# Adding an attention mask with TensorE instead of VectorE, in an eight-core two-layer transformer kernel

## The chip, the cores and the metric

The kernel runs on the eight cores of one Trainium2 chip. Every core works on four of the 32 sequences and reads its own inputs; nothing is exchanged between the cores. The time is in microseconds on the device, of the slowest core. Engines go by the names of the profile: PE is TensorE (matrix products), DVE is VectorE, ACT is ScalarE, POOL is GpSimd, SP issues most transfers.

## What is computed

Two layers, each of an attention and a feed-forward part with a residual. The change lies in the second attention. Cut to what matters:

```python
def _L1_xattn_ref(q, kv, seg_id, ...):          # H=16 heads, HD=128, R=64, LOOKBACK=8, NEG=-1e30
    kv_c = kv @ W_kvc                           # latent keys and values
    q_c = q @ W_dq                              # latent queries
    ...
    scale = 1.0 / np.sqrt(HD + R)
    scores = (einsum('bhqd,bkhd->bhqk', q_nope, k_nope) + einsum('bhqr,bkr->bhqk', q_rope, k_rope)) * scale
    k_ids = jnp.arange(lk)[None, None, :]
    qs = seg_id[:, :, None]
    good = (k_ids <= qs) & (k_ids >= qs - LOOKBACK)
    scores = jnp.where(good[:, None, :, :], scores, NEG)
    attn = softmax(scores, axis=-1)
    out = einsum('bhqk,bkhd->bqhd', attn, v).reshape(b, lq, H * HD)
    return out @ W_o
...
x = x + _L1_xattn_ref(layernorm(x), ctx_2048, itok_BxS_0_1023, ...)
x = x + _L1_ffn_ref(layernorm(x), L1_ffn_w_gate_up, L1_ffn_w_proj)
```

The last feed-forward part rounds its weights to three levels in groups of 64 and then multiplies with them.

## The kernel before

The code is written engine by engine: each stage is a block in which every engine has its own list of instructions, in the order in which the code issues them, and semaphores between them. A block ends when all engines have ended. The change touches the last block, l1_attention_ffn, and two helpers that get its mask ready.

A core holds 4 sequences (BO = 4) of 64 positions (S = 64), 256 rows in all, as two tiles of 128 rows. A score bank is a PSUM bank of 128 partitions by 512 columns for one sequence b: partitions are two times 64 queries (even heads on partitions 0 to 63, odd heads on 64 to 127, called r = 0 and 1), columns are 8 pairs of heads by 64 keys. Four banks, `ps_s[0..3]`, hold the scores of the four sequences; the last two share their banks (`ps_q`) with other things.

For one sequence the chain is: `score_latent(b)` (two products per sequence, one for each r, 96 rows deep, 512 columns), `score(b)` (16 small products, one for each head, adding the rotary part into the same bank), `shift(b)` on VectorE (scale and add the mask, take the maximum of each head, subtract it), `exp(b)` on ScalarE, `divide(b)` on VectorE (sum, reciprocal, and for b = 2 and 3 the multiplication), for b = 0 and 1 the multiplication on GpSimd (L1779), then `turn_probs`, `move_probs`, `weigh`, `move_out` and `project`, on TensorE and ScalarE alternately.

TensorE's order in the block: rotate 0 to 3 (L1793), score_latent 0 and 1 (L1799), score 0 and 1 (L1807), rotate 4 to 7, score_latent 2 and 3, score 2 and 3, turn_probs 0 and 1 (L1819), weigh 0 and 1, turn_groups(2), project(0), turn_probs 2 and 3, weigh 2 and 3, turn_groups(3), project(1) in two parts with turn_x(0) between, then gate_up (L1849), turn_h (L1859), turn_groups(4) and (5) (L726) and project_h (L1866) of the feed-forward part.

VectorE's order at the start: rope(0) to rope(3) (L1656, each reads what one rotate has made) with sums and scales of weight groups between, shift(0), rope(4), shift(1), rope(5), divide(0), rope(6), rope(7), divide(1), shift(2), shift(3), divide(2), divide(3). A shift is L1662, L1664 and L1665; a divide is L1669, L1670 and L1675. Two instructions of VectorE that depend on each other have a semaphore between them (`link`).

GpSimd's order: the rest of weight group 2, the rounding of group 3, then the multiplications of probabilities 0 and 1 (they wait for divide(0) and divide(1)), then `detour(3)` (L710 and L711), and the groups 4 and 5 whole (L688, L689, L690, L697, L710, L711). TensorE's turn_groups(n) waits for the last instruction of group n; turn_groups(5) stands ahead of the last gate_up.

The mask itself, of 128 partitions by 4 by 64, is made by GpSimd in the block of the first attention (`L1Prepare.mask`, L826 to L834): 0 where a key may be seen and -1e30 elsewhere.

Of the kernel before, what the change touches and what calls it, by code (L numbers as in the profile page):

```python
# [13 lines left out]
ACT = mybir.ActivationFunctionType  # L14
ALU = mybir.AluOpType
AX = mybir.AxisListType
F32 = mybir.dt.float32
BF16 = mybir.dt.bfloat16
# [6 lines left out]
P = 128  # L25
B, S, D = 32, 64, 256
BO = B // CORES
# [10 lines left out]
H1, HD1 = 16, 128  # L38
KVC, QC, ROPE = 64, 96, 64
LOOKBACK = 8  # L40
NEG = -1e30
# [7 lines left out]
def need(eng, sem, n):  # L49

    if n > 0:
        eng.wait_ge(sem, n)
# [76 lines left out]
def flat(ap):  # L129

    names = " ".join("abcde"[: len(ap.shape) - 1])
    return ap if len(ap.shape) == 2 else ap.rearrange(f"p {names} -> p ({names})")
# [517 lines left out]
HP = H1 // 2  # L650
# [90 lines left out]
def l1_begin(k):  # L741

    k.g_w = k.sb_later("g_w", [P, NR, NGR, GROUP], BF16)
    k.g_scale = k.sb_later("g_scale", [P, NR, NGR], BF16)
    k.g_inv = k.sb_later("g_inv", [P, NR, NGR])
    k.g_q8 = k.sb_later("g_q8", [P, NGR, GROUP], I8)
    k.g_hat = k.sb_later("g_hat", [P, NGR, GROUP], BF16)
    k.w_dq = k.sb_later("w_dq", [P, KB, QC])
    k.wqr = k.sb_later("wqr", [QC, H1, 2 * ROPE])
    k.wvo = k.sb_later("wvo", [P, HP, D])  # L750
    k.q_tab = k.sb_later("q_tab", [P, S])
    k.kvT = k.sb_later("kvT", [P, 2, OWN])
    k.kT1 = k.sb_later("kT1", [P, OWN])
    k.kv = k.sb_later("kv", [P, BO, P])
    k.mask = k.sb_later("mask", [P, BO, S])
    k.folding = ExitStack()
    k.uqT = k.sb_later("uqT", [P, H1, QC], scope=k.folding)
    k.ukT = k.sb_later("ukT", [P, H1, KVC], scope=k.folding)
    k.uvT = k.sb_later("uvT", [P, H1, KVC], scope=k.folding)
    k.w_o = k.sb_later("w_o", [P, H1, D], scope=k.folding)  # L760
    k.gains = k.sb_later("gains", [P, 2, D], scope=k.folding)
    k.gains_loaded, = k.sems("gains", "loaded")
    k.wqk = k.sb_later("wqk", [P, HP, QC], scope=k.folding)
    (k.g_loaded, k.g_summed, k.g_scaled, k.g_made, k.g_turned, k.g_moved) = k.sems(
        "g", "loaded summed scaled made turned moved")
    k.biased, k.query_loaded, k.qk_loaded, k.qk_made, k.qk_moved, k.vo_loaded, k.vo_made, k.vo_moved, k.kk_made, k.kk_moved, k.kk_by_vec = k.sems(
        "l1", "biased query_loaded qk_loaded qk_made qk_moved vo_loaded vo_made vo_moved kk_made kk_moved kk_by_vec")


class L1Prepare:  # L770
# [8 lines left out]
    def __init__(self, k, banks):  # L779
        self.k = k  # L780
        scope = k.folding
        self.cond = k.sb_later("cond_own", [P, KB, OWN], scope=scope)
        self.w_kvc = k.sb_later("w_kvc", [P, KB, 2 * KVC], scope=scope)
        self.w_kr = k.sb_later("w_kr", [KVC, 2, 2 * ROPE], scope=scope)
        self.tabs = k.sb_later("k_tabs", [P, 2, S], scope=scope)

        self.turn2 = self.cond
        self.seg = k.sb_later("seg", [P, BO], I32, scope=scope)
        self.segf = k.sb_later("segf", [P, BO], scope=scope)
        self.key = k.sb_later("key_index", [P, S], scope=scope)  # L790

        self.ahead = flat(k.g_q8[:]).bitcast(F32)[:, 0:BO * S].rearrange("p (b s) -> p b s", s=S)

        self.ps_c = k.ps_o[:, 0:OWN]
        self.ps_k = banks[1].rearrange("p (j n) -> p j n", j=2)
        self.ps_v = banks[2][:, 0:BO * KVC].rearrange("p (b c) -> p b c", b=BO)
        (self.latent_loaded, self.rope_loaded, self.mask_loaded, self.cleared, self.kv_made, self.kvT_ready, self.raw_made,
         self.kv_turned) = k.sems(
            "w1", "latent_loaded rope_loaded mask_loaded cleared kv_made kvT_ready raw_made kv_turned")
# [26 lines left out]
    def mask(self, pool):  # L826

        k, link, shape = self.k, pool_chain(self.k, pool), [P, BO, S]
        pool.wait_ge(self.mask_loaded, 2 * DMA)
        link(pool.tensor_copy(self.segf[:], self.seg[:]))  # L830
        link(pool.tensor_tensor(k.mask[:], self.key[:].unsqueeze(1).to_broadcast(shape), self.segf[:].unsqueeze(2).to_broadcast(shape), ALU.subtract))
        link(pool.tensor_scalar(self.ahead, k.mask[:], 0.0, NEG, ALU.is_gt, ALU.mult))
        link(pool.tensor_scalar(k.mask[:], k.mask[:], -float(LOOKBACK), NEG, ALU.is_lt, ALU.mult))
        link(pool.tensor_tensor(k.mask[:], k.mask[:], self.ahead, ALU.add))  # L834

    def compress(self, pe):
        pe.wait_ge(self.latent_loaded, 2 * DMA)
# [684 lines left out]
def l1_attention_ffn(k):  # L1522
# [8 lines left out]
    sm = k.sb("a_sm", [P, BO, HP, S])  # L1531
    ex = k.sb("a_ex", [P, BO, HP, S])
# [12 lines left out]
    ps_s = [bank.rearrange("p (h s) -> p h s", s=S) for bank in (ps_s01[0][:], ps_s01[1][:], flat(ps_q[0][:]), flat(ps_q[1][:]))]  # L1545
# [2 lines left out]
    ps_r = [[bank.rearrange("p (h n) -> p h n", n=P) for bank in banks]  # L1548
            for banks in ((flat(ps_q[0][:]), flat(ps_q[1][:])), (flat(ps_q[2][:]), flat(ps_x[:]), ps_p0[:], ps_o0[:]))]
    flat_s = (ps_s01[0][:], ps_s01[1][:], flat(ps_q[0][:]), flat(ps_q[1][:]))  # L1550
    tops = [bank[:, 0:HP] for bank in flat_s]
    totals = [total[:, 0], total[:, 1]] + [bank[:, HP:2 * HP] for bank in flat_s[2:]]
    ps_sums = [flat(ps_x[:])[:, j * NGR:(j + 1) * NGR].unsqueeze(1) for j in range(2)]
    ps_last_sums = flat_s[2][:, 2 * HP:2 * HP + NGR].unsqueeze(1)
# [30 lines left out]
    with nc.Block() as block:  # L1585
        @block.scalar
        def _(act):
            act.activation(k.unused[:], k.ones[:, 0:1], ACT.Exp)

            def exp(b):  # L1590
                act.wait_ge(shifted, b + 1)
                act.activation(ex[:, b], sm[:, b], ACT.Exp).then_inc(exp_ready, 1)  # L1592

            def move_probs(b):
                act.wait_ge(probs_turned, b + 1)
                act.activation(pT[:, b], ps_p[b % 2], ACT.Copy).then_inc(pT_ready, 1)

            def move_out(b):
                act.wait_ge(weighted, b + 1)
                act.activation(oT[:, :, b * S:(b + 1) * S], ps_o[b % 2].rearrange("p (h s) -> p h s", s=S), ACT.Copy).then_inc(oT_ready, 1)  # L1600

            exp(0)
            exp(1)
            move_probs(0)
            move_probs(1)
            exp(2)
            move_out(0)
            move_out(1)
            exp(3)
            move_groups(k, act, 2, ps_g4[0])  # L1610
            move_probs(2)
            move_probs(3)
            move_out(2)
            move_out(3)


            def norm(t):
                act.wait_ge(h_norm[t]["ready"], 1)
                act.activation(flat(h_xn[:, t]), k.x[:, t, :], ACT.Identity, bias=k.shift[:, t:t + 1], scale=k.rstd[:, t:t + 1]).then_inc(h_normed, 1)

            def cut(t):
                act.wait_ge(x_turned, t + 1)
                act.activation(parts[:, 0, t], ps_hx[:, t], ACT.Copy).then_inc(high_ready, 1)
                act.wait_ge(rest_ready, t + 1)
                act.activation(parts[:, 1, t], rest[:, t], ACT.Copy).then_inc(mid_ready, 1)

            def silu(n):
                act.wait_ge(multiplied, n + 1)
                need(act, h_ready, n - 1)
                act.activation(sil[:, n % 2], ps_h[n % 2][0], ACT.Silu).then_inc(sil_ready, 1)  # L1630

            norm(0)
            move_groups(k, act, 3, ps_g4[1])
            cut(0)

            act.activation(k.unused[:], k.ones[:, 0:1], ACT.Silu)
            silu(0)
            norm(1)
            cut(1)
            silu(1)  # L1640
            move_groups(k, act, 4, ps_g4[2])
            silu(2)
            move_groups(k, act, 5, ps_g4[2])
            silu(3)

        @block.vector
        def _(vec):

            vec.wait_ge(k.query_loaded, 2 * DMA)
            link = vec_chain(k, vec)  # L1650
# [8 lines left out]

            def shift(b):  # L1660
                vec.wait_ge(scored, b + 1)
                link(vec.scalar_tensor_tensor(sm[:, b], ps_s[b], float(HD1 + ROPE) ** -0.5,  # L1662
                                              k.mask[:, b:b + 1, :].to_broadcast([P, HP, S]), ALU.mult, ALU.add))
                link(vec.tensor_reduce(tops[b], sm[:, b], AX.X, ALU.max))  # L1664
                vec.tensor_tensor(sm[:, b], sm[:, b], tops[b].unsqueeze(2).to_broadcast([P, HP, S]), ALU.subtract).then_inc(shifted, 1)  # L1665

            def divide(b):
                vec.wait_ge(exp_ready, b + 1)
# [116 lines left out]
        def _(pe):  # L1785
# [10 lines left out]
            def score_latent(b):  # L1796
                keys = slice(b * S, (b + 1) * S)
                for r in range(2):
                    pe.matmul(ps_s[b][r * S:(r + 1) * S], k.qc[:, keys], k.kk[:, r, :, keys], start=True, stop=False)  # L1799

            def score(b):
                keys = slice(b * S, (b + 1) * S)
# [214 lines left out]
```

## Time and profile before

| what | us |
|---|---|
| three runs | 261.2, 260.98, 259.83 (median 260.98) |
| the profiled execution | 259.02 |
| its span on the slowest core (first to last instruction) | 257.2 |
| spans of the eight cores | 255.1 to 257.2 |

The profile is of the slowest core. Its instructions can be read one by one in a timeline: start, length, engine, line, what is written and read, how many instructions the row merges, and in brackets the idle time of the engine just ahead, with what ended it. The chain of waits goes back from the last instruction, at each step to what released it. A matrix product in float32 leaves two records. Ends of products are modelled.

### The profile page before, as it was taken

The page shows a single profiled execution, that of the slowest core. Times are in us where ns is not written, and L with a number is a line of the kernel's source. Part 1 is how long each engine was busy: PE and PEld are TensorE (multiplying, and loading weights), DVE is VectorE, ACT ScalarE, POOL GpSimd, SP SyncE. Part 2 cuts the span into 40 slices and gives each one's busy share as a digit, 9 for nine tenths or more (in the row PEclk, how much of TensorE's full clock was granted, in tenths as well). Part 3 has the DMA queues.
Part 4 walks back from the last instruction along what each step waited for, and adds up shares of the span by engine and source line. Part 5 has one row for each costly group of instructions (what it writes and reads, how often), then busy time and mean ns, then how long its engine had stood idle before and what let it go on. Part 6 is the DMA issues. An engine that isn't in the chain of part 4 may idle for free. (4 is left out here: it accounts for less than half of the span.)

```text
span 257.1 us, 4882 instructions; the slowest of 8 cores (255.1 to 257.2 us)
## 1 busy us (share of the span) xinstructions
PE 201.1 (78%) x1865; PEld 133.3 (52%) x1865; DVE 210.3 (82%) x455; ACT 175.7 (68%) x214; POOL 164.9 (64%) x116
## 2 busy tenths in 40 slices
PE   4589999847586877768667848866786999999795
PEld 3466666537153453434434436532464986764474
DVE  1758588896799999999998998496896599958765
ACT  3317878897698999999998996577877002565410
POOL 8004563630525779689798768799388975999700
PEclk9999999997978899999997999997998699999999
DMA  3999400000599970000000000200000000000001
GB/s 70 281 269 325 118 1 0 3 0 3 93 221 269 301 231 20 0 3 0 3 0 3 0 5 3 82 0 3 0 0 1 3 3 0 0 3 0 0 3 41
DMA packets 9908, 15.15 MB, mean 59 GB/s; under 512 B 1341, under 2 KB 7549, under 8 KB 9662
## 3 DMA queue, kind: packets, MB, share of 16 engines
q1 hardware_dynamic: 7550, 13.28, 17.6%
q0 software_dynamic: 2336, 1.57, 4.6%
q8 instruction: 15, 0.25, 0.4%
q14 instruction: 7, 0.06, 0.1%
HBM read 16.16 MB, written 0.26 MB: 64 GB/s over the span
## 5 line engine op out<-in xcount | busy, mean ns | idle before, releaser
L1077 DVE TENSOR_SCALAR_CACHE_REDUCE neg_scores<-ps_s,neg_q_step 128x1024 f32<-128x1024 f32 x64 | 80.0, 1274 | 4.0 <-PE ps_s L1024 4.0
L1145 POOL TENSOR_SCALAR probsT<-words 128x2048 bf16<-128x2048 uint8 x31 | 58.5, 1897 | 21.7 <-ACT words L1000 12.8
L1106 ACT ACTIVATE probs<-neg_scores,exp_bias 128x2048 uint8<-128x2048 f32 x32 | 63.8, 1996 | 3.0 <-DVE exp_bias L1082 2.9
L1024 PE MATMUL ps_s<-kT,qT 128*128 128x512 bf16 x128 | 37.6, 400 | 7.8 <-DVE neg_scores L1077 5.4
L1034 PE MATMUL ps_w<-ident,probs 128*128 128x128 bf16 x244 | 20.0, 228 | 16.1 <-DVE words L998 9.8
L1034 PEld LDWEIGHTS ps_w<-ident,probs 128*128 128x128 bf16 x244 | 15.7, 102 | 29.4 <-issue 26.2
L538 POOL TENSOR_TENSOR rest<-kf,parts 128x1024 f32<-128x1024 f32 x4 | 8.5, 2130 | 23.1 <-ACT parts L454 23.1
L1000 ACT ACTIVATE words<-ps_w 128x1024 uint16<-128x1024 uint16 x20 | 20.3, 1017 | 3.1 <-PE ps_w L1034 3.1
L354 PE MATMUL ps_k<-w_qkv,condT 128*128 128x256 f32 x64 | 18.1, 416 | 4.2 <-DMA condT<-in_condT 4.0
L1048 PE MATMUL ps_o<-v_int,probsT 128*128 128x16 bf16 x512 | 17.6, 170 | 4.2 <-POOL probsT L1145 2.3
L1024 PEld LDWEIGHTS ps_s<-kT,qT 128*128 128x128 bf16 x128 | 9.3, 99 | 21.4 <-DVE neg_scores L1077 15.6
L1048 PEld LDWEIGHTS ps_o<-v_int,probsT 128*128 128x128 bf16 x512 | 16.2, 97 | 4.8 <-POOL probsT L1145 2.6
L354 PEld LDWEIGHTS ps_k<-w_qkv,condT 128*128 128x128 f32 x64 | 12.0, 209 | 8.5 <-DMA w_qkv<-in_W_k 4.3
L697 POOL TENSOR_TENSOR g_hat<-g_hat,g_scale 128x1024 bf16<-128x1024 bf16 x6 | 11.4, 1896 | 5.6 <-DVE f_h L1378 4.7
L385 PE MATMUL ps_v<-condT,w_qkv 128*128 128x512 f32 x32 | 14.5, 596 | 0.0
L710 POOL TENSOR_TENSOR g_hat<-g_hat,g_w 128x1024 bf16<-128x1024 bf16 x6 | 12.9, 2158 | 0.4
L688 POOL TENSOR_TENSOR g_hat<-g_w,g_inv 128x1024 bf16<-128x1024 bf16 x6 | 11.5, 1911 | 2.6 <-POOLq L1015 2.2
L406 PE MATMUL ps_t<-ident,parts 128*128 128x128 bf16 x128 | 9.7, 241 | 4.2 <-DVE kT L590 2.6
L711 POOL TENSOR_TENSOR g_w<-g_w,g_hat 128x1024 bf16<-128x1024 bf16 x6 | 12.7, 2122 | 0.5
L540 POOL TENSOR_TENSOR parts<-rest,parts 128x1024 bf16<-128x1024 f32 x4 | 8.5, 2129 | 5.3 <-ACT parts L458 5.3
L406 PEld LDWEIGHTS ps_t<-ident,parts 128*128 128x128 bf16 x128 | 8.8, 110 | 5.6 <-DVE kT L590 3.0
L1592 ACT ACTIVATE a_ex<-a_sm 128x512 f32<-128x512 f32 x4 | 2.5, 626 | 12.2 <-DVE a_sm L1665 12.2
(329 smaller groups left out, 475.5 us busy)
## 6 DMA issues: line engine op xcount, KB each, us to landing
w_o<-in_W_oH SPq DMA_DIRECT2D x1, 2048.0 KB, 25.4
condT<-in_condT SPq DMA_DIRECT2D x3, 512.0 KB, 9.0
w<-in_L_ffn_w1T SPq DMA_DIRECT2D x1, 1024.0 KB, 12.8
w<-in_L_ffn_w2T SPq DMA_DIRECT2D x1, 1024.0 KB, 14.4
w<-in_L_ffn_w3T SPq DMA_DIRECT2D x1, 1024.0 KB, 17.8
g_w<-in_L_ffn_w_gate_up POOLq DMA_DIRECT2D x1, 1024.0 KB, 18.0
uqT<-in_W_uqT SPq DMA_DIRECT2D x1, 768.0 KB, 9.9
wqr<-in_W_qr_twice SPq DMA_DIRECT2D x1, 768.0 KB, 16.2
```

The lines of the kernel that those rows point to most:

```text
L354: pe.matmul(ps_k[:, i, :], condT[:, b, tok], w[:, b, D:2 * D], start=(b == 0), stop=False)
L385: last = pe.matmul(ps_v[n % 2][:], w[:, b, 2 * D + c * P:2 * D + (c + 1) * P], condT[:, b, j * 512:(j + 1) * 512], start=(b == 0), stop=(b ...
L406: last = pe.transpose(ps_t[i % TURNED][:, a, :], rows[:, a, :], k.ident16[:])
L710: link(pool.tensor_tensor(hat, hat, w, ALU.subtract))
L711: pool.tensor_tensor(w, w, hat, ALU.add).then_inc(k.g_made, 1)
L1000: eng.activation(to, source, ACT.Copy).then_inc(words_by_act, 1)
L1024: last = pe.matmul(ps_s[m % SLOTS][:, j * 512:(j + 1) * 512], k.qT[:, t, h % 2, h // 2, :], k.kT[:, h // 2, cols], start=True, stop=True)
L1034: last = pe.transpose(to, rows[:, b * P:(b + 1) * P], k.ident16[:])
L1048: last = pe.matmul(k.ps_o[:, n * HD0:(n + 1) * HD0], probsT[:, n % BUFS, b, r, :], k.v_int[:, b, r, h * HD0:(h + 1) * HD0], start=(b + r = ...
L1077: vec.tensor_scalar(neg[:, n % NEGS, c * HALF:(c + 1) * HALF], ps_s[m % SLOTS][:], k.neg_q_step[:, t, h:h + 1], None, ALU.mult, ALU.min, a ...
L1106: act.activation(probs[:, n % BUFS, :], neg[:, n % NEGS, :], ACT.Exp, bias=bias[:, n % BUFS:n % BUFS + 1], scale=-1.0, accum_out=k.expsum[ ...
L1145: pool.tensor_scalar(probsT[:, n % BUFS], flat(words[:, n % WORD_BUFS]).bitcast(U8).rearrange("p (b n r) -> p b r n", r=2, n=P), 1.0, 0.0, ...
```

## The change

The mask becomes a bfloat16 tile. For each sequence and each half r, TensorE multiplies a 64 by 64 identity with the mask, repeated for the eight heads, as the first product of the score bank, and the latent product adds to it. VectorE no longer scales and adds the mask: it takes the maxima from PSUM, into a tile of its own, and subtracts them from the scores in PSUM. The factor 1 / sqrt(192) moves into ScalarE's exponential. GpSimd prepares the mask in a float32 tile of its own and writes bfloat16 with the last of its instructions.

```diff
-    k.mask = k.sb_later("mask", [P, BO, S])
+    k.mask = k.sb_later("mask", [P, BO, S], BF16)
...
+        self.behind = k.sb_later("behind", [P, BO, S], scope=scope)
...
-        link(pool.tensor_tensor(k.mask[:], self.key[:].unsqueeze(1).to_broadcast(shape), self.segf[:].unsqueeze(2).to_broadcast(shape), ALU.subtract))
-        link(pool.tensor_scalar(self.ahead, k.mask[:], 0.0, NEG, ALU.is_gt, ALU.mult))
-        link(pool.tensor_scalar(k.mask[:], k.mask[:], -float(LOOKBACK), NEG, ALU.is_lt, ALU.mult))
-        link(pool.tensor_tensor(k.mask[:], k.mask[:], self.ahead, ALU.add))
+        link(pool.tensor_tensor(self.behind[:], self.key[:].unsqueeze(1).to_broadcast(shape), self.segf[:].unsqueeze(2).to_broadcast(shape), ALU.subtract))
+        link(pool.tensor_scalar(self.ahead, self.behind[:], 0.0, NEG, ALU.is_gt, ALU.mult))
+        link(pool.tensor_scalar(self.behind[:], self.behind[:], -float(LOOKBACK), NEG, ALU.is_lt, ALU.mult))
+        link(pool.tensor_tensor(k.mask[:], self.behind[:], self.ahead, ALU.add))
...
-    tops = [bank[:, 0:HP] for bank in flat_s]
+    tops = k.sb("a_tops", [P, BO, HP])
...
-                act.activation(ex[:, b], sm[:, b], ACT.Exp).then_inc(exp_ready, 1)
+                act.activation(ex[:, b], sm[:, b], ACT.Exp, scale=float(HD1 + ROPE) ** -0.5).then_inc(exp_ready, 1)
...
-                link(vec.scalar_tensor_tensor(sm[:, b], ps_s[b], float(HD1 + ROPE) ** -0.5,
-                                              k.mask[:, b:b + 1, :].to_broadcast([P, HP, S]), ALU.mult, ALU.add))
-                link(vec.tensor_reduce(tops[b], sm[:, b], AX.X, ALU.max))
-                vec.tensor_tensor(sm[:, b], sm[:, b], tops[b].unsqueeze(2).to_broadcast([P, HP, S]), ALU.subtract).then_inc(shifted, 1)
+                link(vec.tensor_reduce(tops[:, b], ps_s[b], AX.X, ALU.max))
+                vec.tensor_tensor(sm[:, b], ps_s[b], tops[:, b].unsqueeze(2).to_broadcast([P, HP, S]), ALU.subtract).then_inc(shifted, 1)
...
-                    pe.matmul(ps_s[b][r * S:(r + 1) * S], k.qc[:, keys], k.kk[:, r, :, keys], start=True, stop=False)
+                    half = slice(r * S, (r + 1) * S)
+                    pe.matmul(ps_s[b][half], k.ident16[half, half], k.mask[half, b:b + 1, :].to_broadcast([S, HP, S]), start=True, stop=False)
+                    pe.matmul(ps_s[b][half], k.qc[:, keys], k.kk[:, r, :, keys], start=False, stop=False)
```

## Rows read from the trace of the kernel before

**Rows 1.** The page: the span, and each engine's busy time, share and instructions

```profile
span 257.1 us, 4882 instructions; the slowest of 8 cores (255.1 to 257.2 us)
PE 201.1 (78%) x1865; PEld 133.3 (52%) x1865; DVE 210.3 (82%) x455; ACT 175.7 (68%) x214; POOL 164.9 (64%) x116
```

**Rows 2.** The chain of waits, its last 40 us: start, length, engine, tile, line

```profile
217.27 2.08 POOL g_hat L710
...
240.94 2.13 POOL g_w L711
243.07 0.14 issue
243.20 0.61 PE ps_as L726 x8
...
246.84 3.46 PE ps_ax L1866 x16
...
254.49 0.48 DVE x L1751
```

**Rows 3.** Timeline of POOL around its two multiplications of probabilities: start, length, idle before

```profile
214.31 1.04 POOL L1779 TENSOR_TENSOR a_probs<-a_ex,a_total 128x512 f32<-128x512 f32 x1 [2.17 <-DVE a_total L1670]
216.23 1.04 POOL L1779 TENSOR_TENSOR a_probs<-a_ex,a_total 128x512 f32<-128x512 f32 x1 [0.87 <-DVE a_total L1670]
```

**Rows 4.** Timeline of DVE from the first shift to the first divide

```profile
207.94 0.69 DVE L1662 SCALAR_TENSOR_TENSOR a_sm<-ps_as,mask 128x512 f32<-128x512 f32 x1 [0.27 <-PE ps_as L1807]
...
210.00 0.68 DVE L1656 TENSOR_TENSOR a_qr<-ps_aq,q_tab 128x512 f32<-128x512 f32 x1
210.60 0.68 DVE L1662 SCALAR_TENSOR_TENSOR a_sm<-ps_as,mask 128x512 f32<-128x512 f32 x1
211.32 0.69 DVE L1664 TENSOR_REDUCE ps_as<-a_sm 128x8 f32<-128x512 f32 x1
...
213.25 0.67 DVE L1669 TENSOR_REDUCE a_total<-a_ex 128x8 f32<-128x512 f32 x1
```

**Rows 5.** Timeline of PE, the scores and the last turn of weights

```profile
205.02 1.94 PE L1799 MATMUL ps_as<-kk,qc 96*64 96x512 f32 x8
206.79 2.04 PE L1807 MATMUL ps_as<-kT,a_qr 128*64 128x64 f32 x64
208.76 1.16 PE L1793 MATMUL ps_aq<-qc,wqr 96*128 96x128 f32 x8
...
214.29 2.47 PE L1807 MATMUL ps_aq<-kT,a_qr 128*64 128x64 f32 x64
216.69 0.66 PE L1819 MATMUL ps_ap<-ident,a_probs 128*128 128x128 f32 x4
...
243.20 0.61 PE L726 MATMUL ps_as<-ident,g_w 128*128 128x128 bf16 x8 [1.34 <-POOL g_w L711]
```

**Rows 6.** Timeline of PE, first and last of twelve bf16 products of 512 columns

```profile
243.65 0.38 PE L1849 MATMUL ps_aq<-wguT,h_parts 128*128 128x512 bf16 x1
...
246.02 0.38 PE L1849 MATMUL ps_as<-wguT,h_parts 128*128 128x512 bf16 x1
```

**Rows 7.** Windows of PE: stretch, length, busy (records under way), clock; L1799, then L928

```profile
204.96:205.02 0.06, 0.00 (x0) 1.00 0.00 0
205.03:205.09 0.06, 0.06 (x2) 1.00 0.00 0
...
169.80:169.86 0.06, 0.00 (x0) 1.00 0.00 0
169.86:169.92 0.06, 0.05 (x2) 1.00 0.00 0
170.16:170.22 0.06, 0.06 (x4) 1.00 0.00 0
```

**Rows 8.** Groups of DVE by line and shape: busy us, mean ns, idle before

```profile
L573 DVE TENSOR_REDUCE ps_small<-ps_k 128x64 f32<-128x1024 f32 x4 | 4.9, 1230 | 10.3 <-PE ps_k L341 10.3
...
L585 DVE TENSOR_REDUCE vmax<-vT 128x2 f32<-128x1024 f32 x4 | 4.7, 1210 | 0.0
```

**Rows 9.** Windows of PE, all lines, the stretch of the latent products

```profile
205.00:207.00 2.00, 2.00 (x17) 1.00 0.00 0
```

## The prediction

> **What bounds the kernel now.** The page comes first: span 257.1 us, PE, DVE, ACT and POOL all busy for two thirds or more [rows 1]. Such averages say nothing of a change in one stage, so I went on to the chain of waits and read it backwards from the end. Over its last 40 us it is almost one engine: GpSimd's work on the weights of the last feed-forward layer runs from 217.27 without a gap to the write of g_w that starts at 240.94 and ends at 243.07; TensorE turns that group at 243.20, and from there TensorE and VectorE run to the last instruction at 254.97 [rows 2]. So the question is what starts GpSimd's run. Its own timeline answers: it stands still 2.17 us and 0.87 us ahead of its two multiplications of probabilities, each time for VectorE's reciprocal L1670 [rows 3]. Whatever moves that second reciprocal (divide(1)) moves the end by as much, as long as TensorE reaches its turn at 243.20 in time. There it now stands idle for 1.34 us [rows 5]. These are the two quantities to follow: GpSimd's start, and TensorE's reserve of 1.34 us.
>
> What sets divide(1) is read from VectorE's timeline: from shift(0) at 207.94 it runs without idle time through rope(4) at 210.00, shift(1) at 210.60 and divide(0) at 213.25 [rows 4]. But the first instruction waits for score(0), whose last product ends with VectorE already standing there, and rope(4) has little room: TensorE's rotate(4) starts at 208.76 and its products end 1.16 us later, at 209.92 [rows 5]. So rope(4) would have been ready only 0.08 us sooner, had VectorE been free. This is the row on which the size of the gain hangs.
>
> **The change, part by part.**
>
> VectorE loses one of three instructions in each shift: scaling and adding the mask. Price: 211.32 - 210.60 = 0.72 us from its start to that of the next one [rows 4]; four of them, two ahead of GpSimd's start. The two that stay now read PSUM. A sum of 1024 columns out of PSUM took 1230 ns, out of SBUF 1210 ns [rows 8], and the removed instruction read PSUM at the same pace as the others, so I take 0 and keep +-0.02 us for each of them.
>
> TensorE gains eight products, four in each half of the batch: 64 x 64 identity by 512 columns of bf16, ahead of the latent product of its rows. The trace has no such form. Nearest in columns and type is L1849 (128 x 128 weights): twelve starts from 243.65 to 246.02, 2.37 / 11 = 0.215 us apart at full clock [rows 6]; the granted clock was 1.00, the level of 2.4 GHz, in the stretch of the latent products as well [rows 9]. The weights are half as wide, which doesn't shorten the stream of columns, so 0.215 is the price of one alone. How many lie one behind another? The latent products write partitions 0 to 63 and 64 to 127 alternately, and their records start two at a time [rows 7]. L928, whose code issues two products for one half and then two for the other, starts two at once as well and has up to four in flight [rows 7]: the two halves of the array run side by side even where neighbours in the code share a half. I therefore let the mask product of one half run beside that of the other: two times 0.215 = 0.43 us for each half of the batch. The lower bound is the same 0.43, since a mask product and the latent product after it share their half and add up in the same bank. The upper bound without overlap is four times 0.215 = 0.86. I take 0.43, as L928 is the nearest row, and call the true amount d.
>
> The first half. Latent products run 205.02 to 206.79, the scores to 208.76, then rotate(4) [rows 5]. All of it moves by d = 0.43. VectorE's shift(0) starts 0.43 later and is one instruction shorter, so VectorE is free at 207.94 + 0.43 + (210.00 - 207.94 - 0.72) = 209.71; but rotate(4) now ends at 209.92 + 0.43 = 210.35. So rope(4) starts at about 210.37 where it started at 210.00: +0.37, and VectorE stands 0.66 us idle. The instruction saved in shift(0) thus buys nearly nothing. That of shift(1) counts in full: +0.37 - 0.72 = -0.35 for divide(0) and divide(1). The exponentials of both are done long before (VectorE does other work between). GpSimd starts 0.35 us sooner, and so ends: g_w is written at 242.72.
>
> The second half. TensorE is 2d = 0.86 late after the second set of mask products, but part of it is room it has: the scores took 208.76 - 206.79 = 1.97 in the first half and 216.69 - 214.29 = 2.40 in the second, where they waited for rope(7) [rows 5]. With rope(7) 0.35 earlier and TensorE later, these 0.43 go. So turn_probs(0) is 0.43 late, and so is what follows in TensorE's order: behind it wait the moves of ScalarE, project, the norms and gate_up, each of which passes on at most 0.43. VectorE's two other saved instructions lie here and only shorten its idle time. TensorE reaches the turn of the last group 0.43 later, GpSimd 0.35 sooner: reserve 1.34 - 0.43 - 0.35 = 0.56 us. It holds, and the end moves with GpSimd. After the turn VectorE and ScalarE are still up to 0.43 late with their part of the last layer, while TensorE is early; nothing of theirs is wanted before the second turn_h, which TensorE reaches after project_h(0), 3.46 us long [rows 2], and that covers it.
>
> Edits at nothing: GpSimd's mask goes to bf16 and a tile of its own, the same instructions in an earlier stage; the factor rides in ScalarE's exponential, which has the same 512 columns and is not waited for; the maxima move to SBUF. If the exponential grew by 0.1 us, VectorE's other work between shift and divide would still hide it.
>
> Sum: span 257.2 - 0.35 = 256.8. The profiled run took 259.02 with that span, 1.8 around it; it becomes 258.7. Against the median of 260.98 the same step gives 260.6.
>
> A rule against this reading: the Trainium skill, "TensorE: Matmul & The Clock Gate", Part 3 (The mechanism), says that matmuls start and end strictly in program order. The starts in pairs of L928 [rows 7] speak against it across the halves of the array. By it the result would be that of the first rival.
>
> **The rivals.**
>
> One: the halves take turns, as a mechanism of this kernel: a mask product of the second half doesn't start until the products of the first half ahead of it in the code are under way. Then d is 0.80 to 0.86. GpSimd moves by 0.86 + 0.02 - 0.08 - 0.72 = +0.08, and TensorE by 1.72 - 0.43 = 1.29, still inside 1.34 + 0.08. The end moves by 0 to 0.1: 261.0. For it: the new products use rows 0 to 63 or 64 to 127 alone, the latent ones 96 rows from the first; no row shows these two mixed. Against it: L928.
>
> Two, slower: the small products break up the pairs altogether, so that the latent products run one at a time. Two side by side now take 1.77 / 2 = 0.885 us, so one alone does too; four of them and four mask products at 0.215 take 4.4 us where 1.77 was taken: d = 2.6. It decides from the point where TensorE arrives after GpSimd: 1.34 + (d - 0.78) = 2d - 0.43, d = 1.0. At d = 2.6 TensorE comes 4.8 later, less 1.34 of reserve: +3.4 us, 264.4.
>
> Three, a larger gain: the mask products hidden entirely. Even so rope(4) is bound by rotate(4), and the gain ends at 0.78 us: 260.2. Only a mishap in my reading of rotate(4)'s end (its end is modelled) would let both saved instructions count, 1.44 us less 0.43: 260.0.
>
> **How the numbers follow.** Forecast 0.60, rival one 0.25, rival two 0.07, rival three 0.08. A measurement of this kernel can tell some 0.5% (1.3 us) from no change; forecast, rival one and rival three all lie within it, so same has 0.86. Rival two gives slower 0.08 with a little for smaller breaks; faster keeps 0.06 from rival three and an unseen gain. The runs shown lie between 259.83 and 261.2, so low is 259.4 (260.2 to 260.6 less the 1.15 by which the fastest run lay under the median, rounded) and high 262.0, which is the median and one microsecond, a d of up to (1.0 + 1.34 + 0.43) / 2 = 1.4; rival two at 264.4 stays out.
>
> **What would show it.** Right: the eight mask products start in pairs; score(0) ends near 208.35; rope(4) has idle time before it, released by rotate(4); GpSimd's second wait ends near 215.9; the idle time of TensorE before the last turn shrinks to about half a microsecond. Wrong: mask products that start one at a time with score(0) near 208.8 (rival one); latent products no longer in pairs, and no idle time of TensorE before the last turn (rival two); divide(1) over 0.8 us sooner (rival three). The forecast of the time falls if the end of the chain is no longer GpSimd's.

## The result and the profile after

The changed kernel is slower. Over six runs each the median is 268.91 us (264.92 to 272.99) against 261.09 (259.76 to 265.12) before; the ratio is 1.019, with an interval of 1.0149 to 1.0231, that is 3.9 to 6.0 us. In some executions of either kernel a few cores run at a lower granted clock and take longer, as cores 4 and 5 did in the profiled one, so this ratio (265.37 against 260.40 us) and those further down leave such executions out, and the rows below are of core 2, which was not disturbed.

Spans of cores, after: us from the first to the last instruction, and mean granted clock of TensorE.

```profile
core 2: 259.5 us, clock 0.961
...
core 4: 270.6 us, clock 0.845
core 5: 263.5 us, clock 0.849
```

Timeline of TensorE after, core 2, first half of the batch and the last turn of weights; it answers to [rows 5].

```profile
201.93 0.40 PE L1799 MATMUL ps_as<-mask,ident 64*64 64x512 bf16 x1
202.26 1.07 PE L1800 MATMUL ps_as<-kk,qc 96*64 96x512 f32 x2
203.26 0.40 PE L1799 MATMUL ps_as<-mask,ident 64*64 64x512 bf16 x1
203.59 1.07 PE L1800 MATMUL ps_as<-kk,qc 96*64 96x512 f32 x2
...
207.16 2.03 PE L1808 MATMUL ps_as<-kT,a_qr 128*64 128x64 f32 x60
209.12 1.16 PE L1792 MATMUL ps_aq<-qc,wqr 96*128 96x128 f32 x8
...
220.09 0.66 PE L1820 MATMUL ps_ap<-ident,a_probs 128*128 128x128 f32 x4
...
245.54 0.61 PE L726 MATMUL ps_as<-ident,g_w 128*128 128x128 bf16 x8
```

Windows of TensorE after, core 2: stretch, length, busy (records under way), clock. The first lies in a mask product, the second in a latent one.

```profile
202.02:202.08 0.06, 0.06 (x1) 1.00 0.00 0
202.50:202.56 0.06, 0.06 (x1) 1.00 0.00 0
```

The reader is to see four things. The rows alternate, mask and latent, one of each; before, eight latent records stood in one row and started two at a time [rows 7], and now, in the two stretches shown, one record is under way where there were two. A mask product takes 202.26 - 201.93 = 0.33 us until the next starts, a latent one 203.26 - 202.26 = 1.00. rotate(4) comes 209.12 - 201.93 = 7.19 us after the first product of the block, where it came 208.76 - 205.02 = 3.74 after it [rows 5]: d = 3.45, eight times what the forecast took. And the last turn of weights has no idle time before it, where it had 1.34 us [rows 5]. The clock is the full one in both.

Timeline of VectorE after, core 2; it answers to [rows 4].

```profile
208.30 0.69 DVE L1663 TENSOR_REDUCE a_tops<-ps_as 128x8 f32<-128x512 f32 x1 [3.72 <-PE ps_as L1808]
209.02 0.69 DVE L1664 TENSOR_TENSOR a_sm<-ps_as,a_tops 128x512 f32<-128x512 f32 x1
210.32 0.69 DVE L1657 TENSOR_TENSOR a_qr<-ps_aq,q_tab 128x512 f32<-128x512 f32 x1 [0.60 <-PE ps_aq L1792]
210.93 0.68 DVE L1663 TENSOR_REDUCE a_tops<-ps_as 128x8 f32<-128x512 f32 x1
```

Timeline of GpSimd after, core 2; it answers to [rows 3] and to the end of [rows 2].

```profile
213.91 1.04 POOL L1778 TENSOR_TENSOR a_probs<-a_ex,a_total 128x512 f32<-128x512 f32 x1 [3.40 <-DVE a_total L1669]
215.82 1.04 POOL L1778 TENSOR_TENSOR a_probs<-a_ex,a_total 128x512 f32<-128x512 f32 x1 [0.87 <-DVE a_total L1669]
216.82 2.13 POOL L710 TENSOR_TENSOR g_hat<-g_hat,g_w 128x1024 bf16<-128x1024 bf16 x1
...
240.33 2.12 POOL L711 TENSOR_TENSOR g_w<-g_w,g_hat 128x1024 bf16<-128x1024 bf16 x1
```

VectorE is as forecast: two instructions at 0.69 us out of PSUM, then 0.60 us of idle time before rope(4), released by rotate(4). GpSimd writes its last group at 242.45, and TensorE turns it only at 245.54, 3.09 us later. The page says the same of the whole chain that ended last, as shares of the span by engine, first before and then after (core 2): GpSimd, with 10% at its head before, is gone from it.

```profile
POOL 10%; PE 6%; DVE 5%; issue 1%; POOLq 0%
...
PE 18%; DVE 3%; ACT 1%; issue 0%
```

The first 200 us of the kernel vary between runs and cores (the block starts between 201.93 and 206.28 on the undisturbed cores of this one execution), but distances from the start of the block's first latent or mask product agree within 0.06 us on all cores but three (4 and 5 of after, 7 of f3_two_by_pe), so everything below is measured from there. The table gives medians over the eight cores in us. "Run" is the L710 with which GpSimd's unbroken run to the end begins, "g_w" the end of its last group, "idle" TensorE's idle time ahead of the last turn.

| kernel | rotate(4) | turn_probs(0) | run | g_w | last turn | idle | end of last product |
|---|---|---|---|---|---|---|---|
| before | 3.74 | 11.66 | 12.21 | 38.03 | 38.18 | 1.34 | 49.17 |
| after | 7.20 | 18.16 | 14.89 | 40.51 | 43.60 | 0 | 54.58 |
| e1_all_rows | 4.15 | 12.06 | 11.85 | 37.53 | 38.30 | 0 | 49.28 |
| e2_masks_first | 4.55 | 12.87 | 12.25 | 37.92 | 38.69 | 0 | 49.67 |
| e3_f32 | 9.87 | 23.51 | 17.57 | 43.28 | 48.42 | 0 | 59.41 |
| e4_one_product | 4.51 | 12.71 | 12.22 | 37.89 | 38.66 | 0 | 49.65 |
| g1_rows_0_63 | 7.20 | 18.16 | 14.90 | 40.51 | 43.59 | 0 | 54.58 |
| g2_rows_0_95 | 4.14 | 12.05 | 11.84 | 37.52 | 38.29 | 0 | 49.28 |
| p1_pe_alone | 7.20 | 18.16 | 15.66 | 41.28 | 43.31 | 0 | 54.30 |
| p2_dve_alone | 3.73 | 11.24 | 11.44 | 37.49 | 37.64 | 1.34 | 48.62 |
| f1_rest_psum | 4.15 | 12.06 | 11.85 | 37.41 | 37.56 | 0.42 | 48.54 |
| f3_two_by_pe | 4.15 | 11.65 | 10.25 | 35.82 | 36.55 | 0 | 47.54 |
| f4_before_order | 3.74 | 12.45 | 11.29 | 36.88 | 37.36 | 0 | 48.35 |

After ends 5.41 us later than before by this table, inside the 3.9 to 6.0 of the times.

### The profile page after: what moved, and what is told of

It is laid out like the page before. It is cut to its first block and busy times, and to the rows that moved or that the text cites. A ratio compares the mean times of both kernels' runs of the same rounds, so it can differ in the third digit from the quotient of the medians.

```text
span 270.6 us, 4874 instructions; the slowest of 8 cores (259.5 to 270.6 us)
## 1 busy us (share of the span) xinstructions
PE 220.6 (82%) x1853; PEld 143.1 (53%) x1873; DVE 208.5 (77%) x451; ACT 175.5 (65%) x214; POOL 164.9 (61%) x116
## 5 line engine op out<-in xcount | busy, mean ns | idle before, releaser
L1035 PE MATMUL ps_w<-ident,probs 128*128 128x128 bf16 x244 | 22.1, 244 | 14.3 <-DVE words L999 9.1
L1035 PEld LDWEIGHTS ps_w<-ident,probs 128*128 128x128 bf16 x244 | 17.7, 109 | 28.4 <-issue 25.8
L1025 PEld LDWEIGHTS ps_s<-kT,qT 128*128 128x128 bf16 x128 | 9.9, 102 | 19.7 <-DVE neg_scores L1078 13.4
L1049 PEld LDWEIGHTS ps_o<-v_int,probsT 128*128 128x128 bf16 x512 | 16.8, 99 | 4.5 <-POOL probsT L1146 2.3
L688 POOL TENSOR_TENSOR g_hat<-g_w,g_inv 128x1024 bf16<-128x1024 bf16 x6 | 11.4, 1902 | 3.8 <-POOLq L1016 3.4
L710 POOL TENSOR_TENSOR g_hat<-g_hat,g_w 128x1024 bf16<-128x1024 bf16 x6 | 12.7, 2125 | 0.4
```

The lines of the kernel that those rows point to most:

```text
L710: link(pool.tensor_tensor(hat, hat, w, ALU.subtract))
L1025: last = pe.matmul(ps_s[m % SLOTS][:, j * 512:(j + 1) * 512], k.qT[:, t, h % 2, h // 2, :], k.kT[:, h // 2, cols], start=True, stop=True)
L1035: last = pe.transpose(to, rows[:, b * P:(b + 1) * P], k.ident16[:])
L1049: last = pe.matmul(k.ps_o[:, n * HD0:(n + 1) * HD0], probsT[:, n % BUFS, b, r, :], k.v_int[:, b, r, h * HD0:(h + 1) * HD0], start=(b + r = ...
```

## The experiments

What makes the products run one by one? The theories: the mask product uses 64 rows of the array and its neighbour 96; bfloat16 and float32 alternate; the halves alternate in an unlucky order; the second half's mask product starts at row 64. The first kernels change one of these each, all else as after.

**e1_all_rows: all 128 rows, the same order, type and columns.** The other half's mask rows meet zeros of the identity, so the sum is the same.

```diff
-pe.matmul(ps_s[b][half], k.ident16[half, half], k.mask[half, b:b + 1, :].to_broadcast([S, HP, S]), start=True, stop=False)
+pe.matmul(ps_s[b][half], k.ident16[:, half], k.mask[:, b:b + 1, :].to_broadcast([P, HP, S]), start=True, stop=False)
```

> The mask product takes all 128 rows (identity columns of one half by the whole mask) instead of the 64 rows of its half; result and order are unchanged. d is what the first half of the batch pays on TensorE; in the changed kernel d was 3.46 us, because mask products took 0.33 and latent products 1.00 us one by one. Theory of the rows (a change between 64 rows and 96 rows of the array empties it and breaks the pairs): the latent products run in pairs again, d = 0.43 to 0.55, time between -0.4 and 0 us of the kernel before. Theory of the type (bf16 against float32 breaks them) and theory of the order (mask and latent product of one half in turn breaks them): d stays near 3.4, +5 us.

Measured: median 261.44 of 10 runs against 261.7 of 19 before; ratio 0.9997 (0.9971 to 1.0023). The loss is gone. TensorE's timeline, core 0:

```profile
207.40 0.41 PE L1799 MATMUL ps_as<-mask,ident 128*64 128x512 bf16 x2
207.64 1.03 PE L1800 MATMUL ps_as<-kk,qc 96*64 96x512 f32 x4
208.50 0.39 PE L1799 MATMUL ps_as<-mask,ident 128*64 128x512 bf16 x2
208.72 1.03 PE L1800 MATMUL ps_as<-kk,qc 96*64 96x512 f32 x4
...
240.64 0.44 PE L1839 MATMUL ps_ax<-ident,h_xn 128*128 128x128 f32 x2 [1.32 <-ACT h_xn L1620]
```

Two mask products share a row, then the four records of two latent products: the halves run side by side again, at 0.24 and 0.86 us a pair, and d = 4.15 - 3.74 = 0.41, the forecast's amount. Type and order are as in after, so neither is the cause alone.

**g1_rows_0_63 and g2_rows_0_95: 64 rows and 96 rows, always from row 0.** In g1 both halves multiply the mask's first 64 rows, in g2 its first 96; the mask of each sequence repeats, so both add what after adds.

```diff
-k.ident16[half, half], k.mask[half, b:b + 1, :].to_broadcast([S, HP, S])
+k.ident16[0:S, 0:S], k.mask[0:S, b:b + 1, :].to_broadcast([S, HP, S])       # g1
+k.ident16[0:QC, 0:S], k.mask[0:QC, b:b + 1, :].to_broadcast([QC, HP, S])    # g2
```

> As the changed kernel, but the mask product of the odd heads (partitions 64 to 127 of the bank) also takes its 64 rows from rows 0 to 63, which hold the same mask. Theory (the number of rows differs from that of the latent product, 64 against 96): nothing changes, mask products 0.33 us and latent products 1.00 us one by one, rotate(4) 7.20 us after the first mask product, time +5. Rival (it is the start at row 64, where the latent product has its rows from 0): pairs return, rotate(4) at 4.2 to 4.7, time within 0.3 of the kernel before.

> As g1_rows_0_63 with rows 0 to 95 of the identity and the mask, just the rows of the latent product (rows 64 to 95 of these identity columns are zero). Theory: mask products side by side, 0.22 to 0.24 us, latent products side by side, rotate(4) 4.15 us after the first mask product as in e1_all_rows. If only all 128 rows made the pairs: 7.20.

Measured, one run each, with before at 259.2 on the same chip: g1 264.66, g2 259.41. TensorE of g1 (core 4), then of g2 (core 2):

```profile
205.37 0.40 PE L1799 MATMUL ps_as<-mask,ident 64*64 64x512 bf16 x1
205.70 1.07 PE L1800 MATMUL ps_as<-kk,qc 96*64 96x512 f32 x2
```

```profile
205.44 0.41 PE L1799 MATMUL ps_as<-mask,ident 96*64 96x512 bf16 x2
205.68 1.03 PE L1800 MATMUL ps_as<-kk,qc 96*64 96x512 f32 x4
```

g1 is after to 0.01 us in every column of the table, g2 is e1. The start row plays no part; the number of rows does, 64 beside 96. That 96 and 128 mix freely, e1 shows.

**e3_f32: 64 rows, but float32 as the latent products.**

```diff
-    k.mask = k.sb_later("mask", [P, BO, S], BF16)
+    k.mask = k.sb_later("mask", [P, BO, S])
...
-pe.matmul(ps_s[b][half], k.ident16[half, half], ...
+pe.matmul(ps_s[b][half], k.ident[half, half], ...
```

> Mask and identity in float32, else as the changed kernel (64 rows, same order). A float32 product of 512 columns takes 0.885 us here. Theory of the type: pairs come back, a sequence takes 0.885 + 0.885, d = 1.77, time +1.8. Theories of the rows and of the order: all one by one, four times (0.98 + 1.00) less 1.77 gives d = 6.2, time 2 x 6.2 - 0.43 - 1.34 = +10.6.

Measured: 271.97, one run, before at 261.7, so 10.3 more (10.6 were expected). TensorE's timeline, core 6:

```profile
207.83 1.07 PE L1799 MATMUL ps_as<-mask,ident 64*64 64x512 f32 x2
208.82 1.07 PE L1800 MATMUL ps_as<-kk,qc 96*64 96x512 f32 x2
```

One type throughout, and still one by one. The alternation of types is out.

**e2_masks_first: 64 rows, both mask products of a sequence ahead of its two latent ones.**

```diff
-                for r in range(2):
-                    half = slice(r * S, (r + 1) * S)
+                halves = [slice(r * S, (r + 1) * S) for r in range(2)]
+                for half in halves:
                     pe.matmul(ps_s[b][half], k.ident16[half, half], ..., start=True, stop=False)
+                for r, half in enumerate(halves):
                     pe.matmul(ps_s[b][half], k.qc[:, keys], ..., start=False, stop=False)
```

> Mask products stay 64 by 64, but both of a sequence come ahead of its two latent products. Theory of the rows: masks side by side, then one emptying of about 0.12 us, latent products side by side, again one: 0.215 + 0.12 + 0.885 + 0.12 = 1.34 us for a sequence, d = 0.9, time +0.1. Theory of the type: the same. Theory of the order: no emptying, d = 0.43, time -0.35.

**e4_one_product: one product of 128 rows and 128 columns for both halves.**

```diff
+                pe.matmul(ps_s[b], k.ident16[:], k.mask[:, b:b + 1, :].to_broadcast([P, HP, S]), start=True, stop=False)
                 for r in range(2):
-                    half = slice(r * S, (r + 1) * S)
-                    pe.matmul(ps_s[b][half], k.ident16[half, half], ..., start=True, stop=False)
-                    pe.matmul(ps_s[b][half], k.qc[:, keys], k.kk[:, r, :, keys], start=False, stop=False)
+                    pe.matmul(ps_s[b][r * S:(r + 1) * S], k.qc[:, keys], k.kk[:, r, :, keys], start=False, stop=False)
```

> One mask product of 128 by 128 for each sequence (whole identity, whole bank) instead of two, ahead of the two latent products. If only the number of rows counts: 0.215 + 0.885 for a sequence, d = 0.43, time -0.35 us. If going from the whole array to its column halves empties it as well, or the type does: 1.34 for a sequence, d = 0.9, time +0.1. Theory of the order: d = 0.43.

Measured: e2 261.27, one run (before 261.7); e4 median 262.51 of 11 runs, ratio 1.0013 (0.9985 to 1.0042). TensorE of e2 (core 0), then of e4 (core 3):

```profile
206.89 0.40 PE L1799 MATMUL ps_as<-mask,ident 64*64 64x512 bf16 x2
207.22 1.08 PE L1801 MATMUL ps_as<-kk,qc 96*64 96x512 f32 x4
```

```profile
207.50 0.38 PE L1797 MATMUL ps_as<-mask,ident 128*128 128x512 bf16 x1
207.82 1.08 PE L1799 MATMUL ps_as<-kk,qc 96*64 96x512 f32 x4
```

With the products of one shape together the pairs return, 64 rows or not. But each change of shape costs: the mask step is 0.33 us in e2 and 0.32 in e4, and the latent pair about 1.01, against 0.215 [rows 6] and 0.885 undisturbed. In e4 the rows fit, but 128 columns of the array turn to 64 and back, and the price is the same; its types and its 128 beside 96 rows are those of e1, where they cost nothing. d = 0.81 and 0.77, twice e1's, where 0.9 was expected.

The trace of the kernel before held a price for such a change. Its four rotates (128 columns) start after the scores (64 columns), and latent products (64 columns) follow them. TensorE of before, core 6:

```profile
209.75 1.06 PE L1793 MATMUL ps_ax<-qc,wqr 96*128 96x128 f32 x8
210.65 1.06 PE L1793 MATMUL ps_ap<-qc,wqr 96*128 96x128 f32 x8
211.54 1.06 PE L1793 MATMUL ps_ao<-qc,wqr 96*128 96x128 f32 x8
212.53 1.94 PE L1799 MATMUL ps_aq<-kk,qc 96*64 96x512 f32 x8
```

From rotate(4) at 208.76 [rows 5] on, the starts lie 0.99, 0.90, 0.89 and 0.99 us apart: the two steps with a change between 64 and 128 columns are about 0.1 us longer.

The weight loads show where the time goes. Below is TensorE's load for a latent product in after (core 2), then the loads for a pair of them in e1 (core 0).

```profile
202.25 0.19 PEld L1800 LDWEIGHTS ps_as<-kk,qc 96*64 96x64 f32 x2 [0.23 <-issue]
...
207.43 0.36 PEld L1800 LDWEIGHTS ps_as<-kk,qc 96*64 96x64 f32 x4
```

In e1 the loads begin 207.64 - 207.43 = 0.21 us ahead of their products, while the mask products run; in after they begin 0.01 us ahead, 0.32 us after the start of the mask product. g2 does as e1 (0.22); g1, e2, e3 and e4 do as after (0.00 to 0.01). So at a change that costs, the next weights are not loaded ahead. Whether the price is this load or something else that the change brings, no run here separates.

**p1_pe_alone and p2_dve_alone: each engine's part by itself.** p1 keeps after's products and gives VectorE its old three instructions. p2 is before with VectorE's two instructions and ScalarE's factor.

```diff
 # p1, against after; p2 makes the opposite edit, against before
-                link(vec.tensor_reduce(tops[:, b], ps_s[b], AX.X, ALU.max))
-                vec.tensor_tensor(sm[:, b], ps_s[b], tops[:, b]..., ALU.subtract).then_inc(shifted, 1)
+                link(vec.scalar_tensor_tensor(sm[:, b], ps_s[b], float(HD1 + ROPE) ** -0.5, k.mask[:, b:b + 1, :]..., ALU.mult, ALU.add))
+                link(vec.tensor_reduce(tops[b], sm[:, b], AX.X, ALU.max))
+                vec.tensor_tensor(sm[:, b], sm[:, b], tops[b]..., ALU.subtract).then_inc(shifted, 1)
```

> TensorE's part of the change alone: the eight mask products as in the changed kernel, while VectorE keeps its three instructions (the mask is added twice, which leaves the probabilities as they are). Theory: the loss is TensorE's; rotate(4) 7.20 us and the turn of the last weights 43.6 us after the first mask product, as in the changed kernel, time +5. Rival (VectorE's reading of PSUM while TensorE writes takes part): the last turn comes clearly sooner than 43.6.

> VectorE's part of the change alone: maxima and subtraction out of PSUM, factor in the exponential, no mask product on TensorE. It leaves the mask out of the computation. Expected by the sum with d = 0: divide 1 0.78 us sooner (the saved instruction of shift 0 buys 0.06, that of shift 1 0.72), time -0.8 us; if VectorE's reads of PSUM were dearer than its reads of SBUF, instructions L1663 and L1664 would take more than 0.69 us each.

Measured, one run each: p1 265.28 (before 259.2), p2 259.78 (before 260.1). By the table, TensorE's part alone adds 54.30 - 49.17 = 5.13 us, nearly the whole loss of 5.41. VectorE's part alone, which leaves the mask out of the computation, moves GpSimd's run by 11.44 - 12.21 = -0.77, but the end by only -0.55, where -0.8 was expected: within the run GpSimd lost 0.23, its L688 taking 2015 ns on the mean of two where it took 1933.

**f1_rest_psum: what eats e1's gain?** In e1 GpSimd's run starts 0.36 us sooner, as forecast, and yet the end is 0.11 later. TensorE stands idle for 1.32 us ahead of turn_x(1) (the last row of e1 above), for a normalization that came late. What was late ahead of it shows on VectorE; below, VectorE and then GpSimd of e1, core 0.

```profile
234.63 1.81 DVE L1710 TENSOR_TENSOR h_parts<-h_rest,h_parts 128x256 bf16<-128x256 f32 x1 [0.48 <-ACT h_parts L1626]
```

```profile
234.26 1.90 POOL L688 TENSOR_TENSOR g_hat<-g_w,g_inv 128x1024 bf16<-128x1024 bf16 x1
```

The subtraction L1710 takes 1.81 us and ends at 236.44, 0.28 after GpSimd's L688 ends at 236.16. The Trainium skill, "SBUF — State Buffer", Who interferes with whom, says that a VectorE instruction with two inputs in SBUF contends with a GpSimd instruction that reads SBUF, and that the port pair they share is an exclusive lock. The trace agrees: both inputs of L1710 lie in SBUF, and it lasts until L688 is over. In e2 and e4 it ends 0.28 and 0.29 us after L688, and in after 0.26 us after L690. f1 is e1 with h_rest kept in PSUM, in place.

```diff
-                vec.tensor_tensor(rest[:, t], ps_hx[:, t], parts[:, 0, t], ALU.subtract).then_inc(rest_ready, 1)
+                vec.tensor_tensor(ps_hx[:, t], ps_hx[:, t], parts[:, 0, t], ALU.subtract).then_inc(rest_ready, 1)
...
-                vec.tensor_tensor(parts[:, 2, t], rest[:, t], parts[:, 1, t], ALU.subtract).then_inc(parts_ready, 1)
+                vec.tensor_tensor(parts[:, 2, t], ps_hx[:, t], parts[:, 1, t], ALU.subtract).then_inc(parts_ready, 1)
```

> As e1_all_rows, and in the last layer the remainder of the normed rows (h_rest) is kept in place in PSUM, so that VectorE's L1710 reads one input from SBUF instead of two. In e1_all_rows GpSimd's start was 0.35 us sooner against the latent products, as forecast, yet TensorE came to the last turn 1.2 us later than its own products make it, and one L1710 took 1.81 us and ended with the GpSimd instruction beside it. Theory: two SBUF inputs wait for GpSimd; then L1710 takes 0.42 in every case, GpSimd ends the chain and the time is 0.35 us under the kernel before. Rival: the 1.2 us come from somewhere else; L1710 may change, TensorE's arrival doesn't, time 0.

Measured: median 259.97 of 12 runs against 260.1 of 29; ratio 1.0009 (0.997 to 1.0049), no difference that the time can tell. The timeline of the three engines, core 2:

```profile
232.40 1.90 POOL L688 TENSOR_TENSOR g_hat<-g_w,g_inv 128x1024 bf16<-128x1024 bf16 x1
...
232.72 0.42 DVE L1709 TENSOR_TENSOR h_parts<-ps_ax,h_parts 128x256 bf16<-128x256 f32 x1 [0.45 <-ACT h_parts L1625]
...
243.09 0.61 PE L726 MATMUL ps_as<-ident,g_w 128*128 128x128 bf16 x8 [0.44 <-POOL g_w L711]
```

Beside the same L688 the subtraction now takes 0.42 us, GpSimd is back at the end of the chain, TensorE has 0.44 us of idle time before the last turn (forecast: 0.56), and the block ends 0.63 us sooner than before's. Of this, 0.36 is GpSimd's earlier start, about the forecast's 0.35; 0.26 is GpSimd's run itself (g_w less run: 25.56 us, before 25.82), which this edit helps too.

**f3_two_by_pe and f4_before_order: a version that beats both?** f3 is f1 with the mask added by TensorE for sequences 0 and 1 alone, ahead of GpSimd's run, by VectorE for 2 and 3; and shift(1) stands ahead of rope(4), divide(1) behind divide(0). f4 takes only h_rest in PSUM and divide(1) behind divide(0) over into before.

```diff
 # f3, against f1 (f4 moves divide(1) alone, in before)
+                    if b < 2:
                         pe.matmul(ps_s[b][half], k.ident16[:, half], ..., start=True, stop=False)
-                    pe.matmul(ps_s[b][half], k.qc[:, keys], k.kk[:, r, :, keys], start=False, stop=False)
+                    pe.matmul(ps_s[b][half], k.qc[:, keys], k.kk[:, r, :, keys], start=(b >= 2), stop=False)
...
             shift(0)
-            rope(4)
             shift(1)
+            rope(4)
             rope(5)
             divide(0)
+            divide(1)
             rope(6)
             rope(7)
-            divide(1)
```

> As f1_rest_psum, but TensorE adds the mask only for sequences 0 and 1 (those ahead of GpSimd's start), VectorE adds it for 2 and 3, and VectorE's order is shift 0, shift 1, rope 4, rope 5, divide 0, divide 1, rope 6, rope 7. Shift 1 fills the 0.6 us in which VectorE stood waiting for rotate(4), and divide 1 no longer waits for two ropes. Expected: GpSimd starts about 2.2 us sooner than in the kernel before, TensorE is at most 0.1 late, and its 1.34 us of idle time at the last turn are used up: time -1.3 us (0.5%). If the ropes moved back hold up the scores of sequence 2, less: -0.6.

> The kernel before (mask on VectorE) with h_rest in PSUM and with divide 1 ahead of rope 6 and rope 7. It tells what f3_two_by_pe owes to the mask on TensorE. Expected: divide 1 is 1.17 us sooner, rope 7 0.87 later, which makes TensorE 0.6 to 0.76 late; TensorE arrives last, time -0.6 us.

Measured: f3 median 258.18 of 12 runs against 260.1, ratio 0.9958 (0.9932 to 0.9983); f4 median 262.2 of 12 runs, ratio 1.0024 (0.9977 to 1.0071). f3 is a gain of about 0.4% over before that the time can tell, and the largest of these kernels. f4 ends 0.82 us sooner in the table, but the time doesn't show it; why not stays open. GpSimd's run starts 1.96 us sooner in f3 (2.2 expected) and 0.92 in f4 (1.17 expected). f4 leaves shift(1) where it was, so what f3 owes to the mask on TensorE and what to the order of shift(1) is not separated. VectorE of f3, core 2:

```profile
209.78 0.69 DVE L1667 TENSOR_TENSOR a_sm<-ps_as,a_tops 128x512 f32<-128x512 f32 x1
210.38 0.68 DVE L1666 TENSOR_REDUCE a_tops<-ps_as 128x8 f32<-128x512 f32 x1
...
211.71 0.68 DVE L1657 TENSOR_TENSOR a_qr<-ps_aq,q_tab 128x512 f32<-128x512 f32 x1
```

shift(1) fills the idle time in which rope(4) (L1657) waited for rotate(4), and GpSimd's run starts at 10.25 instead of 12.21. The end gains 1.63, less than that, because TensorE now sets it: no idle time before the last turn.

## Why the prediction was wrong

**The step that failed** is the price of the mask products: "I therefore let the mask product of one half run beside that of the other: two times 0.215 = 0.43 us". Its evidence, L928, has products of one shape. Here 64 rows of the array alternate with 96, and the runs show that each product then waits for the one ahead: four mask products at 0.33 and four latent ones at 1.00 take about 5.3 us, where the forecast had 1.77 + 0.43 = 2.20. Measured at rotate(4), d is 3.46 and not 0.43. The upper bound of 0.86 was no bound, since it priced the mask products without overlap and let the latent ones keep theirs. Rival one's "for it" had named the mix of rows; e1, g1 and g2 show that it decides.

**Rival two** named this mechanism and both of its signs: no pairs, and no idle time of TensorE before the last turn. The point from which it was to decide, d = 1.0, did not hold: in e1, e2 and e4, with d of 0.41 to 0.81, TensorE already comes last, for the reason given under the second step below. Its price was short: 2.6 for d, as it took the products at their undisturbed pace. Each of the eight costs about 0.115 more (0.33 - 0.215 and 1.00 - 0.885), 0.9 in all. What in the change costs this is not shown; the weights that are no longer loaded ahead are seen beside it. A chance of 0.07 was too little for a mixture of shapes that no row showed; the rotates' longer steps, shown above, were a sign that a change of shape has a price.

**The working behind d** held up to turn_probs(0). GpSimd's run should move by d - 0.78: for d of 3.46, 0.41, 0.81, 0.77 and 6.13 (after, e1, e2, e4, e3) that is 2.68, -0.37, 0.03, -0.01 and 5.35, measured 2.68, -0.36, 0.04, 0.01 and 5.36. turn_probs(0) should move by 2d - 0.43: 6.49 in after, measured 6.50. Less the reserve of 1.34 this makes 5.15 at the last turn; measured 5.42. The 0.27 more lie between turn_probs(0) and the last turn, where L1710 took 1.03 us in after. In p1 the same subtraction took 0.67 us, and the last turn is 43.31 - 38.18 = 5.13 late, without this rest; that fits, but p1 differs in more than this.

**VectorE's part** was right: 0.72 us saved a shift, PSUM read at no extra cost, only shift(1)'s saving counted, rope(4) released by rotate(4).

**A second step failed, hidden by the first.** "each of which passes on at most 0.43" is wrong even at d = 0.41: in e1 GpSimd's sooner start slides L688 under VectorE's L1710, which grows from 0.61 us (L1711 of before) to 1.81. TensorE reaches the last turn 38.30 - (38.18 - 1.34) = 1.46 us later than before, and the forecast's -0.35 becomes +0.11. With that removed (f1) the block ends 0.63 us sooner, 0.36 of it by the earlier start; both are too small for the time to tell.

## What to carry to other kernels

Products on two halves of the array may stop running side by side when another shape is slipped between them: compare the rows and columns used with the neighbours' first. Here 64 rows among 96 broke the pairs, 96 or 128 among 96 did not, so padding the small product to more rows (zeros in the identity cost nothing here) removed the loss; where that can't be done, products of one shape can be grouped, as in e2. An upper bound on added work must let the work around it lose its overlap as well. Moving an engine's start also moves which instructions lie beside which; look for pairs of VectorE and GpSimd instructions on SBUF that will newly meet.

## What the runs showed that was not expected

- A 64-row product among 96-row ones costs 3.46 us for four pairs; the same product over 96 or 128 rows 0.41. Using more of the array is eight times cheaper.
- Products of 128 columns beside products of 64 cost about as much per change as 64 rows beside 96 (e4: 0.32 and 1.01).
- A 0.42 us subtraction on VectorE took 1.81 us with no idle time shown, because both its inputs lay in SBUF while GpSimd worked: a wait that the profile counts as busy.
